# Centred ternary weights, ScalarE silu, one clamp for the FFN weights and the hidden activations, and ternary steps on two engines, in a perceiver block on eight cores

### Which function is being tuned?

```python
x = x + xattn(layernorm(x), ctx, mask)      # 16 heads of 16, gate = sigmoid(xn @ wg.T), out @ wo.T
x = x + attn(layernorm(x))                  # causal, 16 query heads and 4 key/value heads, rope
x = x + ffn(layernorm(x))

def layernorm(x):        return (x - mean(x)) / sqrt(var(x) + 1e-5)
def ternary_linear(x, w):                   # w_qkv (384, 256) and w_proj (256, 256), groups of 128
    wb = bf16(w); scale = clip(mean(abs(wb), group), 1e-8)
    q = clip(round(wb / scale), -1, 1)
    return x @ (wb + (q * scale - wb)).T
def act_quant(x):        s = 127 / clip(max(abs(x), row), 1e-5);  return clip(round(x * s), -128, 127) / s
def weight_quant(w):     s = 1 / clip(mean(abs(w)), 1e-5);        return clip(round(w * s), -1, 1) / s
def bitlinear(x, w):     return act_quant(x) @ weight_quant(w).T
def ffn(x):              return bitlinear(silu(bitlinear(x, w1)) * bitlinear(x, w3), w2)   # hidden 704
```

### What does the change do?

1. The rows of stage B go to `B_qkv` as they are (x1, without the subtraction of the mean and without high and low parts); the ternary qkv weights have their mean over the inputs taken off once instead (`TR`, `TX`). Weights and rows of `B_qkv` and `D_pj` are plain float32.
2. silu is one ScalarE function in place of tanh, an add and a multiply. Its table is loaded in the step `silu`, between the second tile's last exp and `D_yss 1`.
3. The FFN weights are clamped to plus and minus their mean in one pass (on GpSimd), then scaled, rounded and converted in two ScalarE passes. Before there were two VectorE passes and one ScalarE pass.
4. The second activation rounding clamps the output scale instead of two intermediate ones; its right half is scaled on ScalarE.
5. The ternary steps are cut into halves that VectorE and GpSimd share.
6. Context rows lie in SBUF without a pad column, so each load writes 514 values in a row. All five lists and the bank table are reordered.

```diff
@@ lists: WARM steps of TensorE after its first
-        ... ("WARM", 16) ... ("WARM", 18) ... ("WARM", 30), ("D_pj", 0) ... ("WARM", 11) ... ("WARM", 23),
-        ... ("WARM", 34) ... ("WARM", 5) ... ("WARM", 44) ... ("WARM", 47) ...
+        ... ("WARM", 25) ... ("D_pj", 0), ("WARM", 8) ... ("WARM", 10) ... ("WARM", 7) ... ("WARM", 11)
+        ... ("WARM", 13) ... ("WARM", 28) ...
@@ lists: ScalarE
-        ("D_exp", 1, 1), ("D_yss", 1), ("D_yT", 1), ("C_xT", 0), ("C_z", 0, 0), ("C_z", 0, 1), ("FQ", 2),
+        ("D_yT", 0), ("D_yss", 0), ("D_exp", 1, 0), ("D_exp", 1, 1), ("silu",), ("D_yss", 1), ("D_yT", 1), ("FQ", 2),
+        ("C_xT", 0), ("C_z", 0, 0), ("C_z", 0, 1), ("C_z", 0, 2), ("C_xT", 1), ("C_z", 1, 0), ("C_z", 1, 1),
@@ lists: GpSimd
-        ("SPR", 4), ("QBD", 7), ("MB", 7), ("B_root", 0), ("SPR", 5), ("SPR", 6), ("SPR", 7), ("B_root", 1),
-        ("B_rope", 1), ("D_yroot", 0), ("C_root", 0), ("D_yroot", 1), ("C_root", 1),
+        ("MB", 7), ("QBD", 7), ("SPR", 4), ("SPR", 5), ("SPR", 6), ("B_root", 0), ("SPR", 7), ("FR", 0), ("consts",),
+        ("B_root", 1), ("FR", 1), ("B_rope", 1), ("D_yroot", 0), ("FR", 2), ("C_root", 0), ("D_yroot", 1),
+        ("C_root", 1),
@@ tiles
-        cx = sb("cx", [P, B, 2, LKP])
+        cx = sb("cx", [P, B, 2, LK])
-        th, zu, xf = ([cx0[:, at:at + w]] * TILES for at, w in ((0, FF), (FF, FF), (2 * FF, D)))
+        th, hb = ([cx0[:, at + t * FF:at + (t + 1) * FF] for t in range(TILES)] for at in (0, 2 * FF + 4 * D + D // 2))
@@ FFN weights
-                    v.tensor_scalar(fr, fr, finv[:, j:j + 1], 1.0, ALU.mult, ALU.min).then_inc(F_rnd[j], 1)
-                    dve.wait_ge(F_rnd[j], 1)
-                    v.tensor_scalar(fr, fr, -1.0, MAGIC, ALU.max, ALU.add).then_inc(F_rnd[j], 1)
+            engine.tensor_scalar(fraw[j][:, :], fraw[j][:, :], fmean[:, j:j + 1], fneg[:, j:j + 1], ALU.min, ALU.max
+                                 ).then_inc(signal, 1)
+                    act.wait_ge(*when("FR", j))
+                    sc.activation(fraw[j][:, :], fraw[j][:, :], ACT.Copy, bias=MAGIC, scale=finv[:, j:j + 1]).then_inc(F_rnd, 1)
+                    act.wait_ge(F_rnd, j + 1)
                     sc.activation((w13T[0], w13T[1], w2T)[j]..., fraw[j][:, :], ACT.Copy, bias=-MAGIC).then_inc(F_q, 1)
@@ silu and the product
-                    sc.activation(th[t][:, at:at + w], xb(f"C_z{t}{j}")[:, 0:w], ACT.Tanh, scale=zs[t][:, :]).then_inc(C_th, 1)
+                    sc.activation(th[t][:, at:at + w], xb(f"C_z{t}{j}")[:, 0:w], ACT.Silu, scale=zs[t][:, :]).then_inc(C_th, 1)
-                    v.scalar_tensor_tensor(out=zu[t][:, at:at + w], in0=th[t][:, at:at + w], scalar=1.0,
-                                           in1=xb(f"C_z{t}{j}")[:, 0:w], op0=ALU.add, op1=ALU.mult).then_inc(C_zu, 1)
-                    v.tensor_tensor(hb[t][:, at:at + w], zu[t][:, at:at + w], xb(f"C_z{t}{j}")[:, D:D + w], ALU.mult
+                    v.tensor_tensor(hb[t][:, at:at + w], th[t][:, at:at + w], xb(f"C_z{t}{j}")[:, D:D + w], ALU.mult
@@ second rounding
-                    for a, (h0, h1) in enumerate(((0, FH), (FH, FF))):
-                        v.tensor_scalar(hb[t][:, h0:h1], hb[t][:, h0:h1], hsc[t][:, :], MAGIC, ALU.mult, ALU.add
-                                        ).then_inc(C_hi, 1)
+                    v.tensor_scalar(hb[t][:, 0:FH], hb[t][:, 0:FH], hsc[t][:, :], MAGIC, ALU.mult, ALU.add).then_inc(C_hi, 1)
+                    sc.activation(hb[t][:, FH:FF], hb[t][:, FH:FF], ACT.Copy, bias=MAGIC, scale=hsc[t][:, :]).then_inc(C_ha, 1)
@@ rows of stage B (D_yT and D_pj in the same way)
-                    v.tensor_scalar(xn[t][:, :], x1[t][:, :], mv1[t][:, 0:1], None, ALU.subtract).then_inc(B_xn, 1)
-                    split_low(v, xnT[1][t][:, :, :], halves(xb(f"B_xT{t}")), xnT[0][t][:, :, :]).then_inc(B_xTl, 1)
+            copy(x1T[t][:, :, :], halves(xb(f"B_xT{t}"))).then_inc(signal, 1)
-                            last = mm(xb(use)[:, 0:QKV], xnT[z][t][:, k2, :], wqkvT[:, k2, :],
-                                      start=(z == 0 and k2 == 0), stop=(z == 1 and k2 == 1))
+                        last = mm(xb(use)[:, 0:QKV], x1T[t][:, k2, :], wqkvT[:, k2, :], start=k2 == 0, stop=k2 == 1)
@@ mean of the ternary qkv weights over the inputs
+                    v.tensor_reduce(tsum[:, :], tw[:, 0:3, :], AX.X, ALU.add).then_inc(T_dve, 1)
+                    v.tensor_scalar(tmu[:, :], tsum[:, :], 1.0 / D, None, ALU.mult).then_inc(T_dve, 1)
+            engine.tensor_tensor(twc[:, :, :], tw[:, 0:3, :], tmu[:, :].unsqueeze(2).to_broadcast([P, 3, D]), ALU.subtract
```

More of the change, by code:

```diff
@@ L123 @@
-        ("C_hT", 0, 0), ("C_hT", 0, 1), ("C_y", 0), ("WARM", 47), ("C_hT", 1, 0), ("C_hT", 1, 1), ("C_y", 1),
[7 rows of a table added]
+        ("D_QT", 0), ("GATE", 1), ("B_wo", 1), ("B_vr", 0), ("B_xT", 1), ("D_kT", 0), ("B_qkv", 1), ("TT", 2),
+        ("D_M", 0), ("TT", 3), ("D_S", 0), ("D_M", 1), ("B_vr", 1), ("WARM", 25), ("D_kT", 1), ("D_QT", 1),
+        ("D_PV", 0), ("D_S", 1), ("D_yT", 0), ("D_pj", 0), ("WARM", 8), ("D_PV", 1), ("WARM", 10), ("D_yT", 1),
+        ("WARM", 7), ("D_pj", 1), ("C_xT", 0), ("C_z", 0, 0), ("C_z", 0, 1), ("C_xT", 1), ("C_z", 0, 2),
@@ new lines @@
+        ("V", 0), ("EXP", 0, 0), ("EXP", 0, 1), ("K", 2), ("EXP", 0, 2), ("EXP", 0, 3), ("EXP", 1, 0), ("T",),
+        ("EXP", 1, 1), ("V", 1), ("EXP", 1, 2), ("PT", 0, 0), ("EXP", 1, 3), ("K", 3), ("VE",), ("CT", 4),
+        ("EXP", 2, 0), ("EXP", 2, 1), ("EXP", 2, 2), ("EXP", 2, 3), ("EXP", 3, 0), ("EXP", 3, 1), ("GATE", 0),
+        ("EXP", 3, 2), ("Q_q", 1), ("CT", 5), ("EXP", 3, 3), ("PT", 2, 1), ("PT", 2, 0), ("FA", 0), ("V", 3),
+        ("FA", 1), ("EXP", 4, 0), ("CT", 6), ("EXP", 4, 1), ("CT", 7), ("K", 5), ("V", 4), ("EXP", 4, 2),
@@ new lines @@
+        ("EXP", 4, 3), ("K", 6), ("EXP", 5, 0), ("EXP", 5, 1), ("PT", 4, 0), ("EXP", 5, 2), ("EXP", 5, 3), ("FA", 2),
+        ("EXP", 6, 0), ("V", 5), ("EXP", 6, 1), ("K", 7), ("PT", 5, 0), ("EXP", 6, 2), ("TT", 0), ("EXP", 6, 3),
+        ("TT", 1), ("PT", 5, 1), ("EXP", 7, 0), ("EXP", 7, 1), ("B_qkv", 0), ("EXP", 7, 2), ("EXP", 7, 3), ("V", 6),
+        ("V", 7), ("PT", 7, 1), ("PT", 7, 0), ("FQ", 0), ("GATE", 1), ("D_QT", 0), ("B_xT", 1), ("B_vr", 0),
+        ("B_qkv", 1), ("FQ", 1), ("D_exp", 0, 0), ("D_exp", 0, 1), ("D_QT", 1), ("TT", 2), ("TT", 3), ("B_vr", 1),
@@ L158 @@
-        ("C_z", 1, 1), ("C_q", 0), ("C_h", 1, 0), ("C_z", 1, 2), ("C_h", 1, 1), ("C_m", 1, 0), ("C_h", 1, 2),
-        ("C_m", 1, 1), ("C_m", 1, 2), ("C_kap", 1), ("C_q", 1), ("C_y", 0), ("C_y", 1),
[11 rows of a table added]
+        ("D_scale", 0), ("B_e1", 1), ("B_comb", 1, 0), ("B_comb", 1, 1), ("B_wo", 1), ("D_kT", 0), ("B_qkv", 1),
+        ("B_qkroot", 1), ("D_S", 0, 0), ("D_S", 0, 1), ("D_scale", 1), ("D_p4", 0, 0), ("D_p4", 0, 1), ("D_kT", 1),
+        ("D_y", 0), ("D_S", 1, 0), ("D_S", 1, 1), ("D_p4", 1, 0), ("D_p4", 1, 1), ("D_pj", 0), ("D_y", 1),
@@ L160 @@
+        ("C_xq", 0), ("D_pj", 1), ("C_kap", 0), ("C_xq", 1), ("C_h", 0, 0), ("C_kap", 1), ("C_m", 0, 0),
+        ("C_h", 0, 1), ("C_h", 0, 2), ("C_m", 0, 1), ("C_m", 0, 2), ("C_q", 0), ("C_h", 1, 0), ("C_h", 1, 1),
+        ("C_h", 1, 2), ("C_m", 1, 0), ("C_m", 1, 1), ("C_m", 1, 2), ("C_q", 1), ("C_y", 0), ("C_y", 1),
     ],
     "pool": [
-        ("Q_root", 0), ("QBD", 0), ("MB", 0), ("QBD", 1), ("MB", 1), ("MB", 2), ("QBD", 2), ("Q_root", 1), ("CL", 3),
-        ("consts",), ("QBD", 3), ("MB", 3), ("CL", 5), ("MB", 4), ("SPR", 0), ("CL", 4), ("SPR", 1), ("gain",),
@@ L164 @@
[L164 to L166 removed]
+        ("Q_root", 0), ("QBD", 0), ("MB", 0), ("MB", 1), ("MB", 2), ("QBD", 1), ("QBD", 2), ("MB", 3), ("Q_root", 1),
+        ("CL", 3), ("gain",), ("MB", 4), ("QBD", 3), ("SPR", 0), ("QBD", 4), ("QBD", 5), ("SPR", 1), ("CL", 5),
@@ L171 @@
+        ("tp",), ("ctx", 7), ("ctx", 4), ("wo",), ("f", 1), ("f", 2), ("ctx", 5), ("f", 0), ("ctx", 6), ("store", 0),
         ("store", 1),
@@ L176 @@
 MOVABLE = {"CT": ("act", "dve"), "CL": ("dve", "pool"), "K": ("act", "dve"), "V": ("act", "dve"), "PT": ("act", "dve"),
-           "Q_h": ("act", "dve"), "Q_q": ("act", "dve")}
+           "Q_h": ("act", "dve"), "Q_q": ("act", "dve"), "FR": ("dve", "pool"), "TX": ("dve", "pool"),
+           "B_xT": ("act", "dve"), "D_yT": ("act", "dve"),
+           "TG": ("dve",), "TL": ("dve",), "TS": ("dve", "pool"), "TC": ("dve", "pool"),
+           "TD": ("dve", "pool"), "TW": ("dve", "pool")}
 def perceiver(nc, x, ctx, mask, table, wq, wk, wv, wo, wg, w_qkv, w_proj, w1, w2, w3, out):
@@ L222, in perceiver @@
         cosg, sing = sb("cosg", [P, NQK, HD]), sb("sing", [P, NQK, HD])
-        halfneg, half = sb("halfneg", [P, 1]), sb("half", [P, 1])
+        halfneg, half, half2 = sb("halfneg", [P, 1]), sb("half", [P, 1]), sb("half2", [P, 1])
         wk32, wv32 = sb("wk32", [P, 2, D]), sb("wv32", [P, 2, D])
@@ L233, in perceiver @@
         td, tw = tq2, tq1
-        wqkvT = sb("wqkvT", [P, 2, QKV], F32R)
```

(214 more changed lines are left out.)

77 lines of the change are left out of this document (17 added, 60 removed), and 61 rows, old and new, of tables (BANK, SCHEDULE).

### Where does the old version spend its time?

How to read it: one execution, slowest core, us unless ns; L and a number is a source line. 1 busy time by engine, 2 the same in 40 slices (tenths; PEclk the granted TensorE clock), 3 DMA queues, 4 the chain that set the end, 5 groups by cost and what they waited for, 6 DMA issues and landing times.

```text
span 104.2 us, 3174 instructions; the slowest of 8 cores (102.0 to 104.2 us)
## 1 busy us (share of the span) xinstructions
PE 90.3 (87%) x1210; PEld 76.2 (73%) x1212; DVE 82.4 (79%) x257; ACT 65.8 (63%) x165; POOL 42.3 (41%) x81
## 2 busy tenths in 40 slices
PE   5989999899793899899999999998589799798930
PEld 5979887797692669696869976767468689686810
DVE  0334889999999429999989998859869999999920
ACT  0722789799989095979939978856078229424130
POOL 3120788649999930659405320035502425000000
PEclk9999999999999759999999999999999999999998
DMA  2988999998200000000000000000000000000011
GB/s 16 270 259 268 274 286 295 312 335 274 107 4 6 0 0 6 3 0 0 0 6 0 0 0 9 0 6 0 0 0 6 0 3 6 0 0 0 0 53 57
DMA packets 4880, 7.46 MB, mean 72 GB/s; under 512 B 384, under 2 KB 3712, under 8 KB 4864
## 3 DMA queue, kind: packets, MB, share of 16 engines
q1 hardware_dynamic: 4304, 6.46, 20.6%
q10 hardware_dynamic: 560, 0.79, 2.8%
HBM read 6.98 MB, written 0.26 MB: 70 GB/s over the span
## 4 chain that ended last, share of the span: by engine, by line
PE 36%; DVE 18%; POOL 14%; DMA 10%; issue 7%; ACT 7%; SPq 4%; DVEq 0%; POOLq 0%; ACTq 0%
DMA cx<-in_ctx 10%; PE x_ps L1079 6%; PE x_ps L1172 5%; SPq L389 4%; POOL cTl L403 4%; POOL spread L530 3%; PE x_ps L1105 3%; PE o_ps L1192 3%; POOL spread L527 2%; PE x_ps L1265 2%; PE x_ps L1229 2%; PE x_ps L1164 2%; PE x_ps L1212 2%; DVE hm L1001 2%; PE o_ps L1347 2%
## 5 line engine op out<-in xcount | busy, mean ns | idle before, releaser
L1347 PE MATMUL o_ps<-blank 128*128 128x128 bf16 x275 | 17.5, 222 | 0.0
L1347 PEld LDWEIGHTS o_ps<-blank 128*128 128x128 bf16 x275 | 16.2, 100 | 0.5 <-issue 0.2
L602 ACT ACTIVATE pr<-pr,nb 128x257 f32<-128x257 f32 x32 | 16.1, 510 | 0.4 <-DVE nb L794 0.4
L794 DVE CUSTOM_DVE_ANT_0 pr<-x_ps,mbias 128x257 f32<-128x257 f32 x32 | 11.9, 416 | 1.4 <-PE x_ps L1164 1.4
L548 ACT ACTIVATE pt<-x_ps 128x512 f32<-128x512 f32 x15 | 8.9, 599 | 5.5 <-PE x_ps L1172 5.5
L1172 PE MATMUL x_ps<-tab,pr 128*128 128x128 f32 x64 | 10.5, 304 | 0.0
L403 POOL TENSOR_TENSOR cTl<-cx,cTh 128x514 fp32r<-128x514 f32 x5 | 6.4, 1293 | 7.6 <-ACT cTh L548 7.6
L1172 PEld LDWEIGHTS x_ps<-tab,pr 128*128 128x128 f32 x64 | 8.2, 157 | 1.3 <-issue 1.0
L530 POOL TENSOR_TENSOR spread<-rst,tab 128x128 f32<-128x128 f32 x8 | 5.9, 733 | 7.8 <-DVE rst L812 7.8
L1164 PE MATMUL x_ps<-kk,qbd 32*64 32x257 f32 x128 | 5.5, 400 | 2.3 <-POOL qbd L515 2.0
L1079 PE MATMUL x_ps<-wvTh,cTh 128*128 128x256 f32 x32 | 7.0, 300 | 0.6 <-DVE nb L794 0.4
(11 more groups left out here) (207 smaller groups left out, 236.4 us busy)
## 6 DMA issues: line engine op xcount, KB each, us to landing
cx<-in_ctx SPq DMA_DIRECT2D x7, 257.0 KB, 10.7
...
```

Of the source, the lines that this page charges most:

```text
L602: sc.activation(pr[:, g % P_RING, r, :], pr[:, g % P_RING, r, :], ACT.Exp, bias=nb[:, g, r:r + 1], scale=-1.0, accum_out=st[:, g, r:r + 1] ...
L794: v.tensor_tensor_reduce(out=pr[:, g % P_RING, r, :], in0=xb(f"S{g}", r)[:, 0:LK], in1=mbias[:, g % M_RING, :], scale=1.0, scalar=0.1 * NE ...
L1347: mm(o_ps[:, 3 * P:4 * P], blank[:, 0:P], blank[:, 0:P], start=True, stop=True)
```

### What were the times without the change?

| | |
|---|---|
| time, median of 3 runs | 106.37 us (106.29 to 106.38) |
| profiled execution, its own time | 105.97 us |
| its span, slowest core | 104.2 us (cores: 102.0 to 104.2) |
| granted clock, by core | 0.981 to 1.0 |
| TensorE matmul busy | 90.3 us (87%), 17.5 us of it in the later WARM matmuls |
| VectorE busy | 82.4 us (79%) |
| ScalarE busy | 65.8 us (63%) |
| GpSimd busy | 42.3 us (41%) |
| DMA | 4880 packets, 7.46 MB |

### Did it help?

Slower: a run takes 0.95% more time than it did.

| | before | after |
|---|---|---|
| time, median | 106.35 us (106.29 to 106.38) | 107.44 us (107.21 to 107.47) |
| ratio to before, 95% interval | | 1.0095 (1.0075 to 1.0115) |
| profiled execution, its own time | 105.97 us | 107.4 us |
| its span, slowest core | 104.2 us | 105.5 us |
| spans by core | 102.0 to 104.2 us | 101.6 to 105.5 us |

The account below looks back on a forecast made before the run. The prediction took VectorE to bound the kernel around the FFN. Gains of 4.5 us behind stage A, less 1.2 us for w2 rounding, plus 0.8 us in stage A, gave 4.1 us: 102.3 us, range 99.3 to 105.2.

Parts of the forecast that it names:

- The filler term: Ahead of the projection: filler matmuls hold it up for part of 1.78 us; a shorter filler gains 0.5 us.
- the 0.8 us of gain: Stage A: VectorE loses six wide weight passes, DMA packets double in length, GpSimd gets ternary steps; 0.8 us gained.
- its way to lose: Three GpSimd weight clamps hold up square roots; with doubled ScalarE passes and reordered attention, 107.5 us; slower 0.10.
- The FFN term: Around the FFN: 3.4 us off VectorE, less 1.2 us for the doubled w2 passes, so 2.2 us gained.
- silu multiplies: FFN, VectorE: four multiplies of 408 ns and two narrower of perhaps 0.35 us go; 2.3 us gained.
- half a rounding: Second rounding: its right half leaves VectorE, 381 ns a tile, about 0.7 us gained together.
- small row scales: Kappa steps on the chain lose about two small operations of 0.2 us; 0.4 us gained.
- The 1.2 us: Ahead of the FFN's first transpose copy: two ScalarE w2 passes of about 1.47 us, in a gap; 1.2 us lost.
- the 0.6 us forecast: Stage B's two passes for mean and low part, and the mixed heads' low part, may give 0.6 us.

### Why was the prediction wrong?

The forecast was 102.3 us; the kernel took 107.44, 1% more than before. The main cause of the measured outcome is TensorE's clock. The change cut the later filler matmuls, which compute nothing, from 228 to 102. On the slowest core, core 1, TensorE is then busy 3.75 of the 6 us before 78 us, with one idle gap of 2.25 us, and gets a clock of 0.55 for the next 6 us (while it lasts, 1.2 GHz in place of 2.4). With 33 fillers put back into that gap, and 28 into one that follows, the kernel took 104.03 us: its ratio to the kernel before went from 1.0095 to 0.985. The old kernel, with its fillers cut to the same 102 and nothing else changed, lost 2.1%.

**The filler term had the wrong sign.** The forecast saw 30 fillers of 1.78 us on the chain of waits and counted 0.5 us gained by shortening them. It read fillers as mere occupation of an idle engine and asked nothing of the clock. This is the step that failed. In its place the cut cost 2.4% of the time, some 2.6 us: at half the clock eight score matmuls took 2.07 us and not 1.13, four projection matmuls 2.07 and not 1.13. The 0.5 us were not there either. In the old kernel with its fillers cut, on a core whose clock held, the projection began 4.40 us after the key transpose, as it had with 30 fillers ahead of it: behind them stood a wait for ScalarE's copy of the projection weights that ended no sooner.

The other terms are best read on core 6, whose clock in the kernel after stayed at 1.00 up to 100 us. Its span went from 102.4 to 101.6 us:

| part, core 6 | forecast | measured |
|---|---|---|
| cross attention, to its last matmuls with `spread` | 0.8 us gained | 0.8 us gained (60.71 to 59.89 us) |
| from there to the output projection | nothing | 2.2 us lost (3.65 to 5.88 us) |
| from there to the second tile's residual | 0.6 us, and 0.5 for the filler | 0.2 us gained (20.49 to 20.25 us) |
| from there to the end, the FFN | 3.4 less 1.2 us | 1.9 us gained (15.35 to 13.45 us) |

**Cross attention: the 0.8 us of gain was there and was lost at once.** A part of it is the clock between 30 and 40 us, which had been 0.83 on core 6: on the three cores that had kept 1.00 there before, the last spread began at 60.20 to 60.74 us, on the other five at 60.71 to 61.89. The output projection that follows started 1.4 us later than before (65.77 against 64.36). In between VectorE worked off the inverse roots for the first tile's queries and keys, which before were done at 59.18 us, and they were stretched by GpSimd's clamp and copies. On core 1 one operation on 20 elements took 1.23 us, with the clamp moved 0.18, and two more took 1.09 us, then 0.39. That is 1.75 of the 2.2 us lost; on core 6 the same operations took 1.22 and 1.09 us. Moving the clamp and the constants ahead brought the ratio from 1.0095 to 1.003, and with the fillers back as well from 0.985 to 0.976. The forecast did name clamps on GpSimd as its way to lose, but by holding up the square roots queued behind them; it was VectorE they held up. Its price for that case, 107.5 us, lies next to the measured 107.44 by luck: TensorE's clock, the larger loss, was no part of it. The Trainium skill, "SBUF — State Buffer", section "Who interferes with whom", says that a VectorE instruction with two SBUF inputs waits out a GpSimd instruction that reads SBUF, if that one began first, and does not share with it. By that rule the trace agrees: the short operation ends within 0.04 us of the clamp.

**The FFN term was right in kind; its gain and its loss were both too large.** Forecast were 3.4 us off VectorE (silu multiplies, half a rounding, small row scales) less 1.2 us for the doubled passes over w2, so 2.2 us; measured were 1.9. The 1.2 us do not follow from the forecast's own figures (passes of 1.47 us, a gap of half of that), and the loss did not show: with those passes moved out of the way core 6's VectorE began the first silu product at 89.59 us against 89.58. The gross gain was oversized by 1.5 us. With its waits left out, VectorE's work in this stretch fell from 14.2 to 11.7 us, so by 2.5 us. The six silu multiplies, counted at 2.3 us by their lengths, had held it for 1.8 us, because the next instruction starts before the recorded end of the one before it (0.41 us long, 0.33 us to the next start). Each halved rounding saved 0.18 us (0.63 to 0.45 from start to start) and not 0.38. And VectorE waited 0.6 us more: 0.33 for a root on GpSimd, and 1.41 in place of 1.16 for the last matmuls.

**Self attention: the 0.6 us forecast left out the matmuls' price.** The VectorE passes for the mean and the low parts went, but the plain float32 product of w_qkv takes 1.53 us where the two float32r halves took 1.07, and that of w_proj 1.13 us where it had been 0.71. And VectorE's list makes the second tile's q and k wait behind the first tile's scores: on core 6 the key transpose starts 11.0 us after the output projection, before it was 10.6. Later steps won that back, and 0.2 us with it.

With the two losses removed the kernel took 102.95 us, 2.4% under before. So 2.6 us (2.4% of 106) of the forecast 4.1 was in the change, and the lists around it, fillers and clamps, turned that into a loss.
